# A new order of four queues, eight unused products a batch and reworked ends in a three-stage transformer kernel

## What was changed

The start loads ten arrays and two inputs first and the rest behind; the fills of the stacks' constant rows move to GpSimd. The three maximum rows go to the query stack by one transfer on ScalarE's queue in place of three on SyncE's. Per batch eight products of 512 columns are made into the bank of the maxima, after the last of them is read; nothing reads the result. Scatters are spread in another way over the last steps.

```diff
+EARLY = 10
+FILL = 8
...
-    first = nb - 15 + 2 * (i.c - (nb - 4))
-    return [Batch(n) for n in range(first, min(first + 2, nb))]
+    first, count = {nb - 4: (nb - 15, 3), nb - 3: (nb - 12, 3), nb - 2: (nb - 9, 1), nb - 1: (nb - 8, 2), nb: (nb - 6, 2),
+                    nb + 1: (nb - 4, 2), nb + 2: (nb - 2, 1), nb + 3: (nb - 1, 1)}[i.c]
+    return [Batch(n) for n in range(first, first + count)]
...
-                for dst, src in loads:
+                for dst, src in loads[:EARLY]:
                     sp.dma_start(dst, src, allow_slow_non_contiguous=True).then_inc(s_w, 16)
-                sp.wait_ge(s_w, 16 * len(loads))
+                for b in range(2):
+                    sp.dma_start(xb[b][0:64, :], x[b:b + 1].rearrange("a c m -> (a c) m")).then_inc(x_in[b], 16)
+                for dst, src in loads[EARLY:]:
+                    sp.dma_start(dst, src, allow_slow_non_contiguous=True).then_inc(s_wb, 16)
...
-                def load_maxrow(n):
-                    need_alone(sp, passed["sp"], s["mt_ready"], n.before(1, 1))
-                    for part in range(NPART):
-                        sp.dma_start(q_stack[n.par][SROWS + part:SROWS + part + 1, :, :],
-                                     mrow[part * nh:part * nh + nh, :]).then_inc(maxrow_in[n.par], 16)
...
+                def keep_busy(n):
+
+                    need(pe, s["mx_ready"], n.before(nh, nh))
+                    for k in range(FILL):
+                        pe.matmul(b_ps[:, :], identb[:, :], k_stack[n.par][:, 2 * k:2 * k + 2, :], start=True, stop=True)
...
                 def maxrow_copy(n):
                     need(act, s["mt_full"], n.before(1, 1))
                     if has(n + -1, nb):
-                        act.wait_ge(maxrow_in[(n.par + 1) % 2], (n + -1).landed(16 * NPART))
+                        act.wait_ge(maxrow_in[(n.par + 1) % 2], (n + -1).landed(16))
                     act.activation(mrow[:, :], b_bf[0:NPART * nh, 0:ltok], ACT.Copy).then_inc(s["mt_ready"], 1)
+                    load_maxrow(n)
+
+                def load_maxrow(n):
+                    need(act, s["mt_ready"], n.before(1, 1))
+                    need(act, s["sh_full"], (n + -1).before(8))
+                    act.dma_start(q_stack[n.par][SROWS:SROWS + NPART, :, :], mrow[:, :]).then_inc(maxrow_in[n.par], 16)
```

The steps of all four engines get a new order and are cut at another place in the pipeline. Here is the new order of TensorE's whole step (lines of the old order that go are left out; it can be read in the kernel):

```diff
+                    on(C, -1, shifted_scores, 5)
+                    on(B, 2, den, 0)
+                    on(M, 0, max_scores, 10)
+                    on(B, 2, den, 1)
+                    on(M, 0, raw_scores, 1)
+                    on(M, 0, max_scores, 11)
+                    on(C, -1, weighted_transposed, 1)
+                    on(M, 0, max_scores, 12)
+                    on(C, -1, shifted_scores, 6)
+                    on(B, 2, num, 0)
+                    on(B, 2, num, 1)
+                    on(C, -1, weighted, 2, 0)
+                    on(C, -1, weighted, 2, 1)
+                    on(M, 0, max_scores, 13)
+                    on(M, 0, raw_scores, 2)
+                    on(C, -1, shifted_scores, 7)
+                    on(C, -1, weighted_transposed, 2)
+                    on(M, 0, max_scores, 14)
+                    on(B, 2, mix_out, 0)
+                    on(M, 0, max_scores, 15)
+                    on(B, 2, mix_out, 1)
+                    on(M, 0, keep_busy)
+                    on(C, -1, weighted, 3, 0)
+                    on(M, 0, raw_scores, 3)
+                    on(M, 0, max_transposed)
+                    on(C, -1, weighted, 3, 1)
+                    on(X, 1, project_v)
+                    on(A, 3, kv, 0)
                     on(D, -2, x2_transposed)
+                    on(M, 0, raw_scores, 4)
                     on(M, 0, shifted_scores, 0)
+                    on(D, -2, logits)
+                    on(X, 1, max_scores, 0)
+                    on(B, 2, x1_transposed)
                     on(M, 0, shifted_scores, 1)
+                    on(X, 1, max_scores, 1)
                     if counted:
                         positions(counted, i + -2 if D else None)
                     on(C, -1, weighted_transposed, 3)
+                    on(A, 3, kv, 1)
+                    on(X, 1, max_scores, 2)
+                    on(M, 0, shifted_scores, 2)
                     on(B, 2, project, 0, counted)
+                    on(X, 1, max_scores, 3)
+                    on(M, 0, raw_scores, 5)
+                    on(M, 0, weighted, 0, 0)
+                    on(X, 1, max_scores, 4)
+                    on(M, 0, weighted, 0, 1)
+                    on(M, 0, raw_scores, 6)
+                    on(M, 0, shifted_scores, 3)
+                    on(X, 1, max_scores, 5)
                     on(B, 2, project, 1)
+                    on(A, 3, q_tok)
+                    on(M, 0, weighted_transposed, 0)
+                    on(X, 1, max_scores, 6)
+                    on(M, 0, raw_scores, 7)
+                    on(M, 0, shifted_scores, 4)
                     on(C, -1, f_transposed, None if B else counted)
                     on(X, 1, max_scores, 7)
+                    on(M, 0, weighted, 1, 0)
+                    on(M, 0, weighted, 1, 1)
+                    on(X, 1, max_scores, 8)
                     on(C, -1, y_proj, 0)
+                    on(X, 1, raw_scores, 0)
                     on(C, -1, y_proj, 1)
                     on(X, 1, max_scores, 9)
```

And parts of ScalarE's, VectorE's and GpSimd's, in the same manner:

```diff
+                    on(B, 2, rsqrt, 0, "hn_ready", 2)
+                    on(D, -2, rsqrt, 3, "x2_ready", 2)
                     on(M, 0, maxrow_copy)
+                    on(M, 0, cauchy_weights, 2)
+                    on(A, 3, ek_tile, 0)
                     if D:
                         copy_out(i + -2, t_ps, x2_t, "x2t_full", "x2t_ready", (("lg_full", 0),))
                     on(B, 2, rsqrt, 1, "x1_ready", 2)
+                    on(M, 0, softmax_weights, 0)
                     on(C, -1, weighted_copy, 3)
                     if B:
                         copy_out(i + 2, a_ps, x1_t[(i + 2).par], "x1t_full", "x1t_ready", (("v_full", -1),))
+                    on(M, 0, softmax_weights, 1)
+                    on(M, 0, cauchy_weights, 3)
                     on(A, 3, ek_tile, 1)
                     on(M, 0, softmax_weights, 2)
...
+                    on(M, 0, head_max, 14)
+                    if D:
+                        stats(i + -2, 3, lambda lt: h2[(i + -2).par][:, lt, :], "h2_ready", 1, 1)
+                    on(M, 0, head_max, 15)
+                    on(C, -1, norm_quad, 2)
+                    if B:
+                        stats(i + 2, 0, a_half, "mix_full", 1, 1)
+                    on(M, 0, max_parts)
+                    if B:
+                        normalise(i + 2, 0, a_half, hn, "hn_ready", ("hg_ready",))
+                    on(M, 0, magnitudes, 3)
+                    if D:
+                        if has(i + -4, nb):
+                            dve.wait_ge(x2_out[(i + -2).par], (i + -4).landed())
+                        normalise(i + -2, 3, lambda lt: h2[(i + -2).par][:, lt, :], x2[(i + -2).par], "x2_ready", ("x2t_full",))
+                    on(X, 1, v_bias)
                     if B:
                         stats(i + 2, 1, lambda lt: h1[:, lt, :], "h1_ready", 1, 1)
                     on(A, 3, ekv_tile, 0)
                     if B:
                         normalise(i + 2, 1, lambda lt: h1[:, lt, :], x1, "x1_ready", ("hx0_ready", "x1t_full"))
                     on(D, -2, keep_logits)
                     on(X, 1, head_max, 0)
                     on(M, 0, magnitudes, 4)
                     on(X, 1, head_max, 1)
                     if counted:
+                        count(counted)
+                    on(C, -1, norm_quad, 3)
+                    on(X, 1, head_max, 2)
+                    if counted:
+                        gate(counted, counted_last(i, nb), spent)
+                    on(X, 1, head_max, 3)
+                    on(M, 0, magnitudes, 5)
+                    on(X, 1, head_max, 4)
+                    on(A, 3, ekv_tile, 1)
+                    on(M, 0, magnitudes, 6)
+                    if counted:
                         place(counted)
                     on(X, 1, head_max, 5)
...
+                    on(M, 0, polynomial, 4)
+                    on(M, 0, polynomial, 5)
+                    on(B, 2, remainder)
+                    on(M, 0, polynomial, 6)
                     on(B, 2, part_low)
                     on(M, 0, polynomial, 7)
+                    on(X, 1, polynomial, 0)
                     on(C, -1, attention_norm, (ring + 3) % 4)
+                    on(X, 1, polynomial, 1)
+                    on(X, 1, polynomial, 2)
                     on(A, 3, mixer_norm)
                     for n in scattered_in(i, nb):
                         scatter(n, block_of(n, nb))
+                    on(X, 1, polynomial, 3)
                     on(A, 3, residual, (ring + 3) % 4)
```

(201 more changed lines are left out.)

101 lines of the change are left out of this document (removed).

## The program it belongs to

```python
h = tok(x)                                  # k, v, q from x; y = sigmoid(q) * (ew @ (exp(k) v)) / (ew @ exp(k)); layernorm(y @ out_w + x)
h = h + attn(_layernorm(h))                 # 16 heads of 16
    S = q k^T / 4
    W_tau = softmax(S);  W_sigma = 1 / ((1 + |S| / beta)^2 + t^2), normalised
    f = 0.5 * (W_tau @ V) + 0.5 * (W_sigma @ V);  out = x + layernorm(f @ Wo.T + bo)
h = h + ffn(_layernorm(h))                  # 8 experts, the best two of each token, capacity 4096 rows
    disp = rows of the tokens by expert;  eo = gelu(disp @ w_gate) @ w_down
    out = g1 * eo[f1] + g2 * eo[f2]
```

## The kernel as it stood

| engine | busy us | share of the span |
|---|---|---|
| TensorE (PE) | 4362.8 | 90% |
| TensorE weight load (PEld) | 3388.3 | 70% |
| VectorE (DVE) | 3246.6 | 67% |
| ScalarE (ACT) | 2944.0 | 61% |
| GpSimd (POOL) | 2762.1 | 57% |

### One profiled run, no edit

One profiled execution on the slowest core, in us unless ns is written; L12 is line 12 of the kernel. 1 busy time (PEld: TensorE's weight loads), 2 busy tenths in 40 slices (PEclk: granted clock), 3 DMA queues, 4 the chain that ended last, 5 costly groups with the idle time before them and its releaser, 6 DMA issues. The chain is left out here.

```text
span 4841.2 us, 99749 instructions
## 1 busy us (share of the span) xinstructions
PE 4362.8 (90%) x32896; PEld 3388.3 (70%) x32896; DVE 3246.6 (67%) x6440; ACT 2944.0 (61%) x4250; POOL 2762.1 (57%) x2508
## 2 busy tenths in 40 slices
PE   4999999989989988998998998745999999999998
PEld 3666666656666666665665666525999999999997
DVE  3788887768777777786776877643555555555554
ACT  1899988878878877887887887741222222222221
POOL 1555666656656665665665665654555555555553
PEclk8999999999999999998999999877999999999999
DMA  3333333323333322333332333303233233232222
GB/s 99 60 79 67 76 73 65 69 55 78 67 63 61 76 58 65 69 69 61 69 69 54 74 70 62 60 14 87 49 57 62 45 63 63 43 63 45 45 46 33
DMA packets 185681, 300.70 MB, mean 62 GB/s; under 512 B 38180, under 2 KB 158246, under 8 KB 171942
## 3 DMA queue, kind: packets, MB, share of 16 engines
q1 hardware_dynamic: 127910, 228.02, 22.2%
q0 software_dynamic: 57344, 67.41, 8.9%
HBM read 170.80 MB, written 123.21 MB: 61 GB/s over the span
## 5 line engine op out<-in xcount | busy, mean ns | idle before, releaser
L1625 ACT ACTIVATE h_f<-h_ps 128x512 f32<-128x512 f32 x512 | 305.3, 599 | 997.8 <-PE h_ps L1593 980.4
L1001 DVE TENSOR_REDUCE rmax<-b_ps 128x2 f32<-128x512 f32 x1024 | 703.4, 687 | 273.4 <-PE b_ps L611 264.0
L1527 POOL DMA_INDIRECT out<-eo,out_id x256 | 434.7, 1698 | 509.1 <-DMA out<-eo,out_id 322.0
L1277 POOL TENSOR_SCALAR zb<-z_sb,slope,offset 128x512 f32<-128x512 f32 x512 | 409.4, 800 | 540.3 <-DVE z_sb L1025 506.1
L864 ACT ACTIVATE u_sb<-u_sb,one 128x1024 f32<-128x1024 f32 x512 | 588.2, 1149 | 143.1 <-POOL u_sb L1281 130.3
L1025 DVE TENSOR_SCALAR z_sb<-raw_ps 128x1024 int32<-128x1024 int32 x512 | 624.0, 1219 | 70.3 <-PE raw_ps L631 35.3
L1281 POOL TENSOR_TENSOR u_sb<-zb 128x512 f32<-128x512 f32 x512 | 533.6, 1042 | 122.1 <-POOL zb L1277 110.9
L1605 PE MATMUL o_ps<-w_hi,ht_hi 128*128 128x256 f32 x2048 | 581.4, 284 | 0.0
L1605 PE MATMUL o_ps<-w_lo,ht_hi 128*128 128x256 f32 x2048 | 576.7, 282 | 0.0
L1605 PE MATMUL o_ps<-w_hi,ht_lo 128*128 128x256 f32 x2048 | 576.0, 281 | 0.0
L852 ACT ACTIVATE p_sb<-sh_ps 128x1024 f32<-128x1024 f32 x512 | 518.1, 1012 | 78.9 <-PE sh_ps L631 58.9
(11 more groups left out here) (169 smaller groups left out, 9509.4 us busy)
## 6 DMA issues: line engine op xcount, KB each, us to landing
qk_dram<-qkp SPq DMA_DIRECT2D x384, 128.0 KB
q_stack<-qk_dram SPq DMA_DIRECT2D x384, 128.0 KB
k_stack<-qk_dram SPq DMA_DIRECT2D x64, 384.0 KB
xb<-in_x SPq DMA_DIRECT2D x64, 256.0 KB, 4.3
k_stack<-qk_dram SPq DMA_DIRECT2D x64, 256.0 KB
out<-h SPq DMA_DIRECT2D x64, 256.0 KB, 10.8
x_dram<-x SPq DMA_DIRECT2D x64, 256.0 KB, 4.1
w_raw<-in_w_experts SPq DMA_DIRECT2D x8, 2048.0 KB, 8.3
```

The source lines that it names most:

```text
L1001: dve.tensor_reduce(rmax[:, slot(h), :], b_ps[:, :].rearrange("p (l m) -> p l m", l=2), AX, ALU.max)\
L1277: pool.tensor_scalar(zb[:, :], z_sb[b][:, 1, :], slope[:, h:h + 1], offset[:, h:h + 1], ALU.mult, ALU.add)\
L1527: pool.indirect_dma_start(out=out, out_offset=bass.IndirectOffsetOnAxis(ap=out_id[q.b][:, j:j + 1], axis=0), in_=eo[q.b][:, j, :], in_offs ...
```

## Forecast, written ahead of the run

TensorE was taken to set the tower's pace, sometimes starved by the order of in-order queues. Terms: 50 + 70 + 20 - 55 + 45 = 130 us less, 4,705 us, range 4,570 to 4,840 us in 8 cases of 10.

## On the chip

Change in run time: -3.7%.

The changed kernel takes 4,658.95 us (median of four, 4,643.56 to 4,672.59) against 4,835.3 us before: 0.9634 of the time, 95% interval 0.9601 to 0.9667, or 176 us less. The profiled execution took 4,653.29 us, with a span of 4,651.5 us.

A forecast was written before the change was run, and what follows sets the result against it.

The forecast's parts named there:

- the ends: Between tower and experts, earlier weight loading, splitting on VectorE and a dropped barrier save 35 us; the shorter start saves 10 us.
- the routing stall: In the loop, VectorE's 8 us waits for scatters before overwriting the payload, then half-speed score products; removing most saves 50 us.
- the rest of the order: The new order beyond the later gate and scatters, put at 20 us saved.
- 55 of charge: Eight 512-column products where TensorE awaits the maxima cost 1.8 us a batch, 113 us over 64 batches; half charged.
- The missing clock: TensorE's missing 6% of clock over 2,400 us of loop is worth about 140 us; fillers and fewer gaps regain 70 us.
- The side on which it could have ended slower: New order only moves waits, all fillers land on TensorE's path: plus 113 us, less 45 us, about 4,900 us; slower 0.19.

## Review

### Why the prediction was right, and which term was off

The forecast was 130 us less, 4,705 us in a range of 4,570 to 4,840; it came to 176 us less, 4,658.95 us. The main cause of the outcome is the new order together with the unused products that fit it. Without the eight products a batch the changed kernel takes 4,728.0 us, 113 us less than the kernel before as measured beside it (4,840.9 us): that is the order and the ends. With them it takes another 69 us less, because in this order they cost nothing and the granted clock is higher with them, 0.98 against 0.95 from 960 to 2880 us.

The forecast had 115 us for the order and the ends (50 for the routing stall, 20 for the rest of the order, 45 for the ends), and 15 us net for the products (70 of clock less 55 of charge). So the first sum was right and the second much too small. That the first came so close is in part luck: the stall was 17 us short, and the rest some 16 us over.

- **The eight products cost 1.8 us a batch, and half of that is charged, 55 us.** This term was mis-sized, and it is worth more than the whole difference of 46 us between forecast and result. In the new order the charge is zero: a batch at full clock takes 43.92 and 44.11 us with them and 44.00 and 44.26 without. VectorE does other work between the last maximum and the parts of the maxima, so without them TensorE has a wait of 0.93 us a batch there, and its wait for the transfer of the maximum rows is longer, 99.1 us in all against 72.2. The price itself was about right: the same eight in the old order, with next to no wait at that place, cost 99.5 us, and eight more in the new order cost 110 us.
- **The missing clock is worth 140 us, and half comes back, 70 us.** About right in size. The granted clock from 960 to 2880 us rose from 0.94 to 0.98. Without the products it is 0.95, and the time is 69 us longer. A batch at 1.00 takes 44 us and one at 0.90 takes 49; from batch 12 to batch 56, 29 of 44 run at 1.00 with the products and 18 without. A wait of 1.12 us in the place of the 1.6 us of products left the time 56 us longer than the products do. So delay alone does not look like the cause; a delay of the full 1.6 us was not tried. The Trainium skill, "TensorE: Matmul & The Clock Gate", section "What's actually happening", says that the array's clock has two states and that a monitor chooses by how busy the array has been. The two states show here as the same four score products in 0.60 or 1.03 us. That more work keeps the higher state fits the eight products (0.98 against 0.95) but not eight more (0.97).
- **The routing stall is worth 50 us.** The mechanism was right and the size too large. VectorE's wait for the scatters fell from 58.2 to 0.8 us. In the old order, with the write of the payload two score pairs later and nothing else changed, it fell to 6.4 us and the kernel took 4,807.6 us, 33 us less. A routing batch took 53.82 us in place of 58.21, still at a clock of 0.90 (0.91 before), so there the clock was not won back.
- **The rest of the order is worth 20 us.** Of the 113 us without the products, 33 are the later payload, if it is worth the same in the new order, and about 44 the start and the ends (8.0 and 35.9 us between the profiled executions). Some 36 us are left for the rest. That is a remainder and not a measurement, and no run told its parts apart. It may hold one loss: in the old order, the one transfer of the maximum rows on ScalarE's queue alone made the kernel 17 us slower, with TensorE waiting 94.8 us for rows for which it had not waited before. In the changed kernel it still waits 72.2 us for them.
- **The ends are worth 45 us.** Right in kind, 38.1 us in size: 6.5 us at the start and 31.6 us after the last batch's copy of its maxima.
- **The side on which it could have ended slower**, all the products on TensorE's path with the waits only moved, at 4,900 us, did not come about here. The old order behaves that way: with the eight products alone it takes 4,940.4 us, 99.5 us more.

### What to carry to other kernels

Work done only to keep TensorE's clock up was free here where it lay in a wait, and was paid nearly in full where it did not (99.5 and 110 us for eight products a batch). So settle the order first, see which waits are left, and put in no more than fits. Whether such work acts by the clock can be read from the batches: at the same granted clock they took the same time with and without it, and only the share of slow batches changed. The price of a stall in one queue can be tried by moving one call, before a whole order is judged.

### What the runs showed of the hardware that was not expected

The clock fell after short waits. Without the products, a wait of 2.46 us was followed by products at about half speed: the granted clock from 1016.4 to 1022.0 us was 0.70, a mix of the two levels, and four score products took 1.03 us in place of 0.60. In the changed kernel, a wait of 2.01 us was followed by products at full speed: the granted clock from 1006.7 to 1011.0 us was 1.00, the level of 2.4 GHz, and four products took 0.61 us.

Most of the falls that are left stand behind one wait, that for the transfer of the maximum rows. In the changed kernel's timeline from 960 to 2880 us, the score products go 13 times from full to half speed (four of them from 0.60 us to over 1 us, or two from 0.38 to about 0.6). Nine of these falls come within 2.4 us of the end of such a wait, of 0.94 to 2.87 us. Without the products there are 24 falls, and 21 of them come so. Not every such wait has a fall behind it: there are 39 of them in that stretch with the products and 41 without. One case in the changed kernel:

```profile
1444.80 0.60 PE L636 MATMUL sh_ps<-q_stack,k_stack 99*128 99x256 bf16 x4 [2.87 <-DMA q_stack<-mrow]
...
1447.57 1.06 PE L636 MATMUL sh_ps<-q_stack,k_stack 99*128 99x256 bf16 x4
```

So the wait for the transfer that the change moved to ScalarE's queue comes ahead of most of the clock that the changed kernel still loses. No run tried the new order with the rows sent earlier or in the old way.

More unused work did not hold the clock better. With sixteen products, TensorE was busy for 1,828.58 of the 1,920 us from 960 to 2880, and the clock was 0.97; with eight it was busy for 1,813.94 us at 0.98. The wait for the maximum rows is almost gone with sixteen (5.7 us in that stretch, against 45.2 with eight), and yet the clock fell, often behind shorter waits for VectorE's normalised rows, at most 1.0 us long. Why it fell in those batches is open.
